# Turn, projections, splits, stores and loads of the next batch eight steps later in an attention and expert kernel

**Profiler page.** How to read it: one execution, slowest core, us unless ns; L and a number is a source line. 1 busy time by engine, 2 the same in 40 slices (tenths; PEclk the granted TensorE clock), 3 DMA queues, 4 the chain that set the end, 5 groups by cost and what they waited for, 6 DMA issues and landing times.

```text
span 956.1 us, 18344 instructions
## 1 busy us (share of the span) xinstructions
PE 699.1 (73%) x5690; PEld 555.0 (58%) x5753; DVE 692.9 (72%) x1938; ACT 614.6 (64%) x1584; POOL 597.8 (63%) x812
## 2 busy tenths in 40 slices
PE   2668765777688768656887788878888595885952
PEld 1445454456566656444666576757667574785942
DVE  3775877878788878867988788877887885453532
ACT  3796976977888678856887688777766374110000
POOL 3774655965666467797655488667775387244374
PEclk8799988979999989977999899888998898998985
DMA  3454432422323143301444154424453245578841
GB/s 88 125 143 100 133 92 89 166 73 76 107 89 96 28 137 102 101 27 51 136 138 118 63 178 153 125 65 144 150 148 115 75 145 169 179 238 257 268 166 34
DMA packets 85055, 116.82 MB, mean 122 GB/s; under 512 B 9395, under 2 KB 65118, under 8 KB 84958
## 3 DMA queue, kind: packets, MB, share of 16 engines
q1 hardware_dynamic: 80862, 107.25, 37.3%
q0 software_dynamic: 4096, 8.40, 2.8%
HBM read 92.99 MB, written 26.82 MB: 125 GB/s over the span
## 4 chain that ended last, share of the span: by engine, by line
DVE 27%; PE 26%; POOL 15%; issue 14%; ACT 11%; DMA 5%; SPq 1%; POOLq 0%; DVEq 0%; ACTq 0%; PEldq 0%
DVE modt L840 7%; DVE nmax L1013 7%; POOL ering L580 6%; PE misc L1095 5%; ACT ering L783 5%; PE tbank L1082 3%; ACT tring L731 3%; POOL og L653 3%; PE upbank L1136 3%; PE upbank L1128 3%; PE misc L1035 3%; POOL x_scratch L637 2%; DVE mid L990 2%; PE misc L1042 2%; DMA o_scratch<-osl 2%
## 5 line engine op out<-in xcount | busy, mean ns | idle before, releaser
L580 POOL TENSOR_TENSOR ering<-ering,rden 128x512 f32<-128x512 f32 (+3 forms) x512 | 356.8, 722 | 251.8 <-DVE rden L828 250.3
L783 ACT ACTIVATE ering<-sbank,nmax 128x512 f32<-128x512 f32 (+3 forms) x512 | 269.6, 531 | 107.0 <-DVE nmax L1013 102.3
L840 DVE SCALAR_TENSOR_TENSOR modt<-tring,ha,tbank 128x512 f32<-128x512 f32 (+1 forms) x384 | 249.5, 650 | 76.9 <-ACT tring L731 76.8
L731 ACT ACTIVATE tring<-tbank,hb,hs 128x512 f32<-128x512 f32 (+1 forms) x384 | 264.5, 713 | 45.6 <-PE tbank L1082 42.7
L1013 DVE TENSOR_REDUCE nmax<-sbank 128x1 f32<-128x512 f32 (+3 forms) x512 | 235.9, 482 | 38.4 <-PE sbank L1153 37.1
L1082 PE MATMUL tbank<-ident,ering 128*128 128x128 f32 x1280 | 218.1, 290 | 52.5 <-DVE modt L840 47.4
L1082 PEld LDWEIGHTS tbank<-ident,ering 128*128 128x128 f32 x1280 | 151.8, 150 | 84.5 <-POOL ering L580 30.8
L1151 PE MATMUL sbank<-kstack,qstack 128*128 128x384 bf16 (+3 forms) x449 | 118.9, 307 | 26.6 <-DMA kstack<-k_scratch 13.4
L783 ACT ACTIVATION_READ_ACCUMULATOR ering<-sbank,nmax 128x1 f32 x512 | 106.2, 207 | 0.0
L1153 PE MATMUL sbank<-causal,identb 128*128 128x128 bf16 x512 | 101.7, 229 | 4.5 <-issue 1.3
L1136 PE MATMUL upbank<-wr,mid 128*128 128x128 f32 x480 | 70.9, 294 | 31.4 <-DVE mid L990 31.0
(11 more groups left out here) (166 smaller groups left out, 855.0 us busy)
## 6 DMA issues: line engine op xcount, KB each, us to landing
wr<-w_scratch SPq DMA_DIRECT2D x99, 578.0 KB, 4.2
xg<-x_scratch SPq DMA_DIRECT2D x21, 256.0 KB, 3.1
o_scratch<-osl SPq DMA_DIRECT2D x21, 256.0 KB, 5.4
w_scratch<-L_ffn_W SPq DMA_DIRECT2D x16, 256.0 KB
q_scratch<-qpart SPq DMA_DIRECT2D x24, 128.0 KB
k_scratch<-kpart SPq DMA_DIRECT2D x24, 128.0 KB
qstack<-q_scratch SPq DMA_DIRECT2D x32, 96.0 KB
kstack<-k_scratch SPq DMA_DIRECT2D x32, 96.0 KB
```

The lines of the kernel that those rows point to most:

```text
L580: g.tensor_tensor(e, e, rden[:, h % ERING, i:i + 1].to_broadcast([P, w]), ALU.mult).then_inc(s_prob, 1)
L731: a.activation(tring[:, n % TRING, 0:w], tbank[:, c, 0:w], ACT.Tanh, bias=hb[:, h % H:h % H + 1], scale=hs[:, h % H:h % H + 1]).then_inc(s ...
L783: a.activation(ering[:, h % ERING, P_OFF[q]:P_OFF[q] + w], sbank[:, Q_BANK[i], Q_COL[i]:Q_COL[i] + w], ACT.Exp, bias=nmax[:, h % ERING, i: ...
L840: v.scalar_tensor_tensor(modt[:, mod_place(h), CHUNK_OFF[c]:CHUNK_OFF[c] + w], tring[:, n % TRING, 0:w], ha[:, h % H:h % H + 1], tbank[:, ...
```

**Starting point.**

| | before |
|---|---|
| median of 3 runs | 959.53 us |
| lowest, highest | 956.25, 960.18 us |
| profiled execution: time, span | 957.82, 956.1 us |
| granted TensorE clock, mean | 0.902 |
| PE busy (matmul) | 699.1 us, 73% |
| VectorE busy | 692.9 us, 72% |
| ScalarE busy | 614.6 us, 64% |
| GpSimd busy | 597.8 us, 63% |
| chain that ended last, largest shares | VectorE 27%, PE 26%, GpSimd 15%, issue 14%, ScalarE 11%, DMA 5% |

**Reference program.**

```python
qkv = x @ W_attn + b_attn
q, k, v = jnp.split(qkv, 3, axis=-1)                       # 16 heads of 8
att = where(causal, q @ k.T / sqrt(8), -inf)
probs = softmax(att)
fire = sigmoid(softplus(steepness) * (probs - abs(threshold) * 0.1))
mod = probs * (fire + sigmoid(leak) * (1.0 - fire))
mod = mod / (sum(mod, axis=-1) + 1e-08)
x = layernorm(x + (mod @ v) @ W_proj + b_proj)
t = x @ W_in + b_in
route = top 2 of softmax(t @ W_gate + b_gate), normalised  # by token, over 8 experts
mid = relu(einsum('nd,edh->neh', t, W1) + b1)
eout = einsum('neh,ehd->ned', mid, W2) + b2
x = layernorm(x + einsum('ne,ned->nd', route, eout) @ W_out + b_out)
```

**Patch.** The turn of the next batch's `x` goes from offset 33 to 41, the projections of q, k and v from 35, 37 and 44 to 43, 45 and 52. The splits on GpSimd go from 36, 38, 41 and 43 to 44, 46, 49 and 51, those on ScalarE from 39 and 41 to 47 and 49, the stores from 45 to 53 and the first stack load from 48 to 56. The one product `c2` goes from step 46 to 38. The amounts of work and data stay as they were. The new offset of k, 45, is also one of the offsets of `pv` (16 times the group, plus 29); `pv` comes first in `misc` there.

```diff
@@ -69,7 +69,7 @@
 YT_TURN, PROJ, LN1_AT, POW1_AT, LN1B_AT, T1T, HROW, HT, GATE, POS = 81, 83, 84, 85, 87, 88, 90, 92, 96, 100
 SLOTS_AT, SCATTER_AT, T1B_AT = 101, 105, 120
-XT, QPROJ, KPROJ, VPROJ, C2_AT = 33, 35, 37, 44, 46
+XT, QPROJ, KPROJ, VPROJ, C2_AT = 41, 43, 45, 52, 38
@@ -482,9 +482,9 @@
-                    if o == 45 and b + 1 < B:
+                    if o == 53 and b + 1 < B:
                         store_parts(b + 1)
-                    if o == 48 and b + 1 < B:
+                    if o == 56 and b + 1 < B:
                         sp.wait_ge(s_split_st, 96 * (b + 2))
                         sp.wait_ge(s_scores, STEPS * b + 48)
                         load_stack(b + 1, 0)
@@ -609,10 +609,10 @@
                 for n in range(2):
-                    b = batch_at(s, 36 + 2 * n)
+                    b = batch_at(s, 44 + 2 * n)
                     if b is not None and b + 1 < B:
                         split_rest(b + 1, n)
-                    b = batch_at(s, 41 + 2 * n)
+                    b = batch_at(s, 49 + 2 * n)
                     if b is not None and b + 1 < B:
                         split_third(b + 1, n)
@@ -768,7 +768,7 @@
                 for n in range(2):
-                    b = batch_at(s, 39 + 2 * n)
+                    b = batch_at(s, 47 + 2 * n)
                     if b is not None and b + 1 < B:
                         second_part(b + 1, n)
```

**After the run.** Slower: a run takes 0.95% more time than it did.

The changed kernel took 966.86 us in the median of 5 runs (965.24 to 969.99), the kernel before 957.47 us (956.25 to 960.18) in 5 runs. The ratio is 1.0095, with a 95% interval of 1.0079 to 1.0112, so the change costs 9.1 us (0.0095 x 957.5). The forecast was slower, but only by 2 us.

A forecast was written before the change was run, and what follows sets the result against it. The prediction took no engine alone as the bound: PE, VectorE and ScalarE pass tiles in order. Its terms, -6 - 1.5 + 7.7 + 1.7, gave about +2 us, hence 961.5 us, range 952 to 971.

The forecast's parts named there:

- No single engine is the bound: Attention part: PE, VectorE and ScalarE hand tiles round in order, so a stall on one soon reaches the others; no size.
- The choice of experts keeps VectorE busy: Around offsets 32 to 38: clearing work gains 2 us in each of three `pos` batches, 0.5 us in three others with gate.
- k behind pv makes PE wait: Offset 45: PE waits for ScalarE's copy of pv, some 1.1 us with the hand-back, in seven batches 7.7 us.
- the copies of k cost nothing that is counted: The k copy, now in ordinary steps, was left out of the sum as an upside risk to the time.
- the 0.33 us taken for the time until the copy starts: Offset 45: part of PE's wait behind pv, 0.33 us until ScalarE's copy starts, before 0.60 us for the copy.
- lands late at the tightest boundary: Start of a batch: stack loads come eight steps, some 9.3 us, later against 10.2 us of room; PE waits about 1.7 us once.
- the others have room: Other batch boundaries: the later stack loads still have room; no wait of PE was counted there.
- The other side: Faster case: PE's 4.09 us stalls return nearly whole, wait behind pv hidden by work ahead; 949 us, chance of faster 0.31.

**Why the prediction had the direction right and the size wrong.**

The main cause of the measured 9.1 us is that the k projection shares its step with pv, the product of the modulated tiles with v, while the projection of q stands close ahead of it. With k alone put one step ahead of pv, everything else as changed, the kernel took 961.74 us and the ratio fell from 1.0095 to 1.0038, which is 5.5 us of the 9.1, with intervals that lie apart. Behind pv, k has to wait until ScalarE has copied pv out of their common PSUM bank, and the next score tile (q times k of a head, from which VectorE takes the maxima) stands behind k: over seven batches the time from the end of pv to that tile was 2.4 us before, 16.3 us with the change and 2.4 us with k one step earlier.

Most of the cost goes when that delay goes, but the delay does not make it alone. With k behind pv and only the turn, the projection and the splits of q left in their old places, the same time was 16.2 us, and the kernel was only 0.23% slower (0.9999 to 1.0048). In steps 44 to 47 of batches 1 to 6, where pv and k stand, that kernel took 52.5 us, the one with k one step ahead of pv 51.9 us, the changed one 57.1 us and the kernel before 44.7 us. Why the two together cost so much more is not settled. With the turn and q two steps earlier and k behind pv the ratio was 1.0061, 3.3 us less than with the change; the intervals overlap and the trace does not show where the 3.3 us come from, so this share of q is likely rather than settled. With q and k both two steps earlier only 0.11% was left (0.9989 to 1.0033), no measurable cost. The projection of v and the product `c2` moved too, and no run moved them alone.

1. **No single engine is the bound, and a stall on one soon reaches the others.** This was right. Busy times hardly moved, while VectorE's idle time ahead of the row maxima rose from 38.4 to 60.0 us.

2. **The choice of experts keeps VectorE busy, so that clearing PE and ScalarE beside it gives back little: 6 us and 1.5 us.** The mechanism was right and the size a little low. PE's wait ahead of `pos`, the places of the experts, in batch 3 fell from 4.09 us to 1.33 us, and the heads of steps 32 to 39 in batches 1 to 6 took 10.7 us less, against the 7.5 us of the sum. In the three batches with `pos` it was 5.6 us against the 6 us forecast; in the three others it was 5.1 us against 1.5 us, so the miss lies there. The waits did not come back whole: the three before added up to 10.9 us, and the new one that ends with VectorE's `picked` still makes 3.1 us.

3. **k behind pv makes PE wait 1.1 us in each of seven batches, 7.7 us, and the copies of k cost nothing that is counted.** The wait itself was nearly right: 8.7 us, seven times. Its working was not quite: the 0.33 us taken for the time until the copy starts is ScalarE's own idle time. The copy in that row began 0.16 us after pv had ended, and in batch 1 of the changed kernel 0.88 us after, behind ScalarE's exponentials.

   The failed step is that this wait was booked as the whole cost of the moved work, with the copy of k left out of the sum. In steps 40 to 55 of batches 1 to 6 the loss was 19.0 us, not 7.7. What stands behind the wait was not priced. In the changed kernel k's product (0.96 us until the next score tile started) stands ahead of that tile in PE's order, the two copies of k stand ahead of ScalarE's tanh, and yt, the turning of pv's result, waits 1.01 us for them. VectorE idled 2.27 us for the score tile in batch 1 where it had idled 1.22 us.

   Nor was the plain price of two projections among ordinary heads in the sum. With q and k at 41 and 43, and nothing behind pv, these steps took 11.1 us more than before. With the splits, stores and loads alone late they took 7.8 us less than before, so set against that kernel the projections, v and `c2` cost 18.9 us there. These are readings of one profiled execution of each kernel. The projections had been partly hidden under VectorE's choice of experts, where only 10.7 us came back.

4. **The stack, the q and k parts that the next batch loads back from DRAM, lands late at the tightest boundary, 1.7 us, and the others have room.** The size came out by luck: PE waited 1.6 us in all. The boundary that had been picked, the start of batch 2, waited only 0.30 us; 1.31 us arose at the start of batch 1, which was said to have room. It had 20.4 us of it, but the eight steps took 16.4 us there and not 9.3 us. With k four steps later still, its splits three to four, the stores two and the load one, the waits were 23.6 us in seven batches and the kernel took 981.85 us, so the change had used up nearly all the room there was. With the splits, stores and loads alone late the ratio was 0.9987 (0.9966 to 1.0008): that half of the change is free on balance, with 5.1 us of waits for the stack against 7.8 us won in steps 40 to 55.

5. **The other side: PE's 4.09 us stalls come back nearly whole and the wait behind pv is hidden.** Neither happened, by the numbers of points 2 and 3.

With what was read in the two traces in the places of the prediction's terms the sum is -10.7 + 19.0 + 1.6 = 9.9 us. The two profiled executions differ by 12.1 us and the medians by some 9.1 us, so the sum has the right size, but it is no proof to the microsecond.

The Trainium skill, "Perfetto Trace Analysis", section "Optimizing Tensor Performance", Matmuls, advises that independent matmul groups rotate through different PSUM banks, so that the copy out of one overlaps the products of the next. The trace agrees from the other side: q, pv, k and yt all use the one bank, called `misc`, and PE stood still 1.53 us in batch 1 between pv and k. A second bank was not tried: the kernel already fills eight, three with score tiles, three with turned tiles, one with the experts' products and `misc`.

**What to carry to other kernels.**

When two products share one bank in one step of an in-order schedule, price not only the wait for the copy but all that is queued behind the second product: here the wait was 8.7 us and the heads around it lost 19.0 us, and moving one product by a single step took away 5.5 us of 9.1. Look at which step the copying engine has the copy in: here it was the next one, so PE had to wait for ScalarE to get there. Do not carry such a price from one schedule to another: with the turn, projection and splits of q left in their old places the same delay of the score tiles (16.2 us) went with only 0.23%. Work that stands beside another engine's long stretch is partly hidden there; before it is moved out, count what it will cost in full where it lands. See how much room the loads have at every boundary, as the same eight steps took 9.3 us in one batch and 16.4 us in another.

**What was not expected of the hardware.**

- Little room was left for the stack. With the k projection four steps later than in the change, its splits three to four, the stores two and the first load one, the waits for `kstack` rose from 1.6 us in two batches to 23.6 us in seven.
- The cost of one wait is not a constant of the kernel: PE waited 8.6 us for pv's copy at a ratio of 1.0023 and 8.7 us at 1.0095, and the time from the end of pv to the next score tile, over seven batches, was 16.2 and 16.3 us.
